# A second staging room for expert weights, a resident routing table, and residual reloads from another queue

## What was changed

Staging and `v` become one area. Loads 0, 1 and 2 use the old room; from 3 on, odd loads use the first 12 tiles of `v`, which are free once the dense tiles 0 to 11 are stored, and a load waits for the splits of the load two before. The rows gathered for the slots and their results move to the last four tiles of `v`. The splits of a run's first slot are taken one matrix at a time, the first at the slot's beginning. The table in HBM is laid out by partition and read once by one DMA. Residual reloads are issued by ScalarE, and not by SyncE. The loop over the slots is unrolled.

```diff
+    def stage(self, l, m):
+        at = 0 if isinstance(l, int) and l < 3 else l % 2 * (MATS * DC * HID)
+        return self.rooms[:, bass.ds(at + m * DC * HID, DC * HID)]
     def load(self, sp, l, expert=None):
+        early = isinstance(l, int) and l < 4
         for m in range(MATS):
-            if not (isinstance(l, int) and l == 0):
-                sp.wait_ge(self.w_lo, l * MATS + (m + 1 - MATS))
+            if not early:
+                sp.wait_ge(self.w_lo, l * MATS + (m + 1 - 2 * MATS))
+                sp.nop().then_inc(self.w_held, 1)
+            elif l in (1, 2):
+                sp.wait_ge(self.w_lo, (l - 1) * MATS + m + 1)
+            if not (early and l == 0):
+                sp.wait_ge(self.landed[m], l * 16)
+                sp.nop().then_inc(self.w_held, 1)
...
-        x, y = room[:, 0:2, :], room[:, 2:4, :]
+        x, y = room[:, TILES - 4:TILES - 2, :], room[:, TILES - 2:, :]
+        LAST = TILES // 4 * 16
-        pairs = sb("pairs", [P, 4, 2], I32)
+        pairs = sb("pairs", [P, SLOTS, 2], I32)
...
+        def steps(body):
+            for n in range(N):
+                body(Step(n))
...  (SyncE)
-                    if a.known and a.n + 1 < TILES:
-                        load_residual(a.n + 1)
+                    if a.n == TILES - 3:
+                        for k in range(TOPK):
+                            sp.wait_ge(sent[k], TILES * 16)
+                        sp.dma_start(pairs[:, :, :], t["table"].rearrange("(p s) w -> p s w", p=P)
+                                     ).then_inc(pairs_in, 16)
-                    if a.routed and a.known and a.at == 0:
+                    if a.n == TILES - 2:
+                        for u in range(1, 4):
+                            sp.wait_ge(stored[u], LAST - 16)
                         weights.load(sp, 3, value(sp, "next", 0, 0, EXPERTS - 1))
...  (GpSimd)
-                            pool.wait_ge(stored[rows.at], 16)
+                            pool.wait_ge(stored[rows.at], LAST)
...  (ScalarE)
+                    if a.n < TILES:
+                        load_residual(a.n)
+                    split = splits(a) if a.routed else None
+                    if split:
+                        act.wait_ge(u_ps, a.n)
+                        act.nop().then_inc(held, 1)
+                        split(0)
                     act.wait_ge(g_ps, a.n + 1)
                     act.activation(sg[:, :], ps_g[:, :], ACT.Silu).then_inc(sg_ok, 1)
                     if a.near(1):
                         x_high(a.near(1))
-                    if a.routed and not (a.known and a.at == 0):
+                    if split:
+                        split(1)
+                    if a.routed and not (a.at == 0):
                         out(a.near(-1))
-                    split(a, (0,))
                     act.wait_ge(h_ps, a.n + 1)
                     act.activation(hh[:, :], ps_h[:, :], ACT.Copy).then_inc(hh_ok, 1)
...
-                    split(a, (1, 2))
+                    if split:
+                        split(2)
...  (routing on VectorE, at the end of place: the row of a pair in the new table)
+        step(dve, TT(flat(part), flat(at_k), low[:, :], ALU.bitwise_and))
+        step(dve, TS(flat(whole), flat(at_k), 1.0 / P, None, ALU.mult))
+        step(dve, TS(flat(turned), flat(part), SLOTS - 1.0 / P, None, ALU.mult))
+        step(dve, TT(flat(plan["row"]), flat(whole), flat(turned), ALU.add))
```

More of the change, by code:

```diff
@@ L866, with __init__ @@
 class Weights:
-    def __init__(self, nc, ctx, t):
+    def __init__(self, nc, ctx, t, rooms):
         self.t = t
+        self.rooms = rooms
+        self.w_held = ctx.enter_context(nc.semaphore("w_held"))
         self.W = ctx.enter_context(nc.sbuf_tensor("W", [P, 2, MATS, 2, DC, HID], F32R))
-        self.stage = ctx.enter_context(nc.sbuf_tensor("stage", [P, MATS, DC * HID], F32))
         self.landed = [ctx.enter_context(nc.semaphore(f"w_landed{m}")) for m in range(MATS)]
@@ L884, in chunk @@
         return self.W[:, bass.ds(l % 2, 1), m, part, c, :].rearrange("p a n -> p (a n)")
+    def stage(self, l, m):
+        at = 0 if isinstance(l, int) and l < 3 else l % 2 * (MATS * DC * HID)
+        return self.rooms[:, bass.ds(at + m * DC * HID, DC * HID)]
     def load(self, sp, l, expert=None):
+        early = isinstance(l, int) and l < 4
         for m in range(MATS):
-            if not (isinstance(l, int) and l == 0):
-                sp.wait_ge(self.w_lo, l * MATS + (m + 1 - MATS))
+            if not early:
[6 more added lines that the diff above has]
+                sp.nop().then_inc(self.w_held, 1)
             src = self.t[("ws1", "wsg", "ws2")[m]] if expert is None else \
                 self.t[("w1", "wg", "w2")[m]][bass.ds(expert, 1), :, :, :].rearrange("a p c n -> p (a c) n")
-            sp.dma_start(self.stage[:, m, :].rearrange("p (c n) -> p c n", c=DC), src).then_inc(self.landed[m], 16)
+            sp.dma_start(self.stage(l, m).rearrange("p (c n) -> p c n", c=DC), src).then_inc(self.landed[m], 16)
     def split_high(self, act, l, m):
         act.wait_ge(self.landed[m], l * 16 + 16)
-        act.activation(self.part(l, m, 0), self.stage[:, m, :], ACT.Copy).then_inc(self.w_hi, 1)
+        act.activation(self.part(l, m, 0), self.stage(l, m), ACT.Copy).then_inc(self.w_hi, 1)
     def split_low(self, dve, l, m):
         dve.wait_ge(self.w_hi, l * MATS + m + 1)
-        dve.tensor_tensor(self.part(l, m, 1), self.stage[:, m, :], self.part(l, m, 0).bitcast(F32),
+        dve.tensor_tensor(self.part(l, m, 1), self.stage(l, m), self.part(l, m, 0).bitcast(F32),
                           ALU.subtract).then_inc(self.w_lo, 1)
@@ L1138, in routing @@
     num_some = sb("num_some", [P, E])
+    at_k = sb("at_k", [P, TOPK, T], I32)
+    part = sb("part", [P, TOPK, T], I32)
+    low = sb("low", [P, TOPK * T], I32)
+    whole = sb("whole", [P, TOPK, T])
+    turned = sb("turned", [P, TOPK, T])
     const_in = sem("const_in")
@@ L1177, in constants @@
                   allow_small_or_imprecise_dtypes=True).then_inc(pset, 1)
+        pool.memset(low[:, :], P - 1).then_inc(pset, 1)
         pool.iota(number[:, :], pattern=[[1, E]], base=0, channel_multiplier=0,
@@ L1181, in constants @@
                   ).then_inc(pset, 1)
-        pool.wait_ge(pset, n + 7)
+        pool.wait_ge(pset, n + 8)
     def exponentials(act):
@@ L1188, in prefixes @@
     def prefixes(pe):
-        pe.wait_ge(pset, 10)
+        pe.wait_ge(pset, 11)
         pe.wait_ge(c, SELECTED)
@@ L1198, in select @@
         dve.wait_ge(const_in, 16)
-        dve.wait_ge(pset, 10)
+        dve.wait_ge(pset, 11)
         step(dve, RED(m1[:, :], logits[:, :, :], AXX, ALU.max))
@@ L1253, in place @@
             step(dve, TT(pos_k[:, k, :, :], is_k[:, k, :, :], pos[:, :, :], ALU.mult))
-            step(dve, RED(plan["row"][:, k, :], pos_k[:, k, :, :], AXX, ALU.add))
+            step(dve, RED(at_k[:, k, :], pos_k[:, k, :, :], AXX, ALU.add))
             step(dve, TT(w_k[:, k, :, :], is_k[:, k, :, :], w[:, :, :], ALU.mult))
@@ L1257, in place @@
                      w_k[:, k, :, :], AXX, ALU.add))
+        flat = lambda a: a[:, :, :].rearrange("p k t -> p (k t)")
+        step(dve, TT(flat(part), flat(at_k), low[:, :], ALU.bitwise_and))
+        step(dve, TS(flat(whole), flat(at_k), 1.0 / P, None, ALU.mult))
+        step(dve, TS(flat(turned), flat(part), SLOTS - 1.0 / P, None, ALU.mult))
+        step(dve, TT(flat(plan["row"]), flat(whole), flat(turned), ALU.add))
         assert count[0] == PLACED
@@ L1297, in routing, with __init__ @@
             "dve": (select, rows, place, runs, loads), "steps": c, "constants_ok": pset}
-SELECTED, PLACED, ROUTED = 13, 45, 67
+SELECTED, PLACED, ROUTED = 13, 49, 71
 class Step:
[L1309 to L1316, removed]
-    def near(self, k):
[L1320 to L1326, removed]
+    def __init__(self, n):
+        self.n, self.routed = n, n >= TILES
+        self.at = n - TILES if self.routed else n
+        self.u = n % 2
+        self.first = n == 0
+    def near(self, k):
+        return Step(self.n + k) if 0 <= self.n + k < TILES + SLOTS else None
 def experts(nc, t, keep, logits, plan, weights):
@@ L1342, in experts @@
         room = keep["q"]
-        x, y = room[:, 0:2, :], room[:, 2:4, :]
+        x, y = room[:, TILES - 4:TILES - 2, :], room[:, TILES - 2:, :]
+        LAST = TILES // 4 * 16
+        assert MATS * DC * HID == (TILES - 4) * D
         sg = sb("sg", [P, HID], F32)
@@ L1349, in experts @@
         hl = sb("hl", [P, HID], F32R)
-        pairs = sb("pairs", [P, 4, 2], I32)
-        pair_in = [sem(f"pair_in{r}") for r in range(4)]
+        pairs = sb("pairs", [P, SLOTS, 2], I32)
+        pairs_in = sem("pairs_in")
         r_in = [sem(f"r_in{u}") for u in range(4)]
@@ L1377, in experts @@
         split_at = {TILES - 6: (0,), TILES - 5: (1,), TILES - 4: (2,)}
[L1379 to L1392, removed]
+        def steps(body):
+            for n in range(N):
+                body(Step(n))
```

(136 more changed lines are left out.)

## The program it belongs to

```python
def _expert_ffn(x, w1, wg, w2):
    return jax.nn.silu(x @ w1) * (x @ wg) @ w2
output = _expert_ffn(x, Ws1, Wsg, Ws2)            # the shared expert, all tokens
gate_probas = jax.nn.softmax(x @ gate_w + gate_b, axis=-1)
_, topk_idxs = jax.lax.top_k(gate_probas + biases, 3)     # 3 of 7 experts
...
for e in range(7):
    w_e = jnp.sum(topk_probas * (topk_idxs == e), axis=-1)
    output = output + _expert_ffn(x, W1[e], Wg[e], W2[e]) * w_e[..., None]
```

## Baseline

| what | value |
| --- | --- |
| time, median of 3 runs | 1293.63 us (1290.66 to 1294.19) |
| profiled execution: its time | 1286.77 us |
| profiled execution: its span, mean granted clock | 1285.0 us, 0.945 |
| PE (TensorE) busy | 1188.8 us, 93% of the span |
| DVE (VectorE) busy | 592.7 us, 46% |
| ACT (ScalarE) busy | 546.0 us, 42% |
| POOL (GpSimd) busy | 381.8 us, 30% |
| DMA `v<-out` (residual reloads), 16 of 256 KB | median 3.7 us from issue to landing |
| DMA `stage<-in_w`, 14 of 1 MB | median 8.0 us |

### Its profile

The page is one execution under the profiler, slowest core; times in us unless marked ns, Lnnn a source line. Parts: engine busy times, 40 slices in busy tenths (PEclk is TensorE's granted clock), DMA queues, the critical chain, the costliest instruction groups (busy, mean ns, idle before and its releaser), DMA issues.

```text
span 1285.0 us, 20564 instructions
## 1 busy us (share of the span) xinstructions
PE 1188.8 (93%) x6136; PEld 841.2 (65%) x6137; DVE 592.7 (46%) x1298; ACT 546.0 (42%) x986; POOL 381.8 (30%) x377
## 2 busy tenths in 40 slices
PE   4698999999999998997998997999989999899995
PEld 3476445445444443886786875888878888788884
DVE  3326687777777873453752545122232222422221
ACT  3462776776776774342221335222242222422221
POOL 7231233333333312111077013222223222323231
PEclk9655999999999998997998998999999999999998
DMA  4720211211211211422167545423253232532322
GB/s 155 19 67 17 50 40 31 64 34 34 63 39 34 58 43 45 162 99 74 41 100 100 163 158 175 122 55 62 52 147 65 50 65 51 145 65 57 57 58 34
DMA packets 66470, 94.80 MB, mean 74 GB/s; under 512 B 25366, under 2 KB 25622, under 8 KB 66276
## 3 DMA queue, kind: packets, MB, share of 16 engines
q1 hardware_dynamic: 52260, 64.98, 20.0%
q0 software_dynamic: 14144, 28.99, 11.9%
HBM read 49.62 MB, written 27.37 MB: 60 GB/s over the span
## 4 chain that ended last, share of the span: by engine, by line
PE 45%; DMA 3%; issue 2%; DVE 2%; ACT 1%; ACTq 1%; DVEq 0%; SPq 0%; POOL 0%; POOLq 0%
PE e_ps_g L46 14%; PE e_ps_y L46 14%; PE e_ps_u L46 13%; DMA v<-out 2%; PE e_ps_h L1555 2%; PE e_ps_x L1518 2%; ACT W L897 1%; ACTq L1396 1%; DVE W L901 0%; DMA out<-v,e_pairs 0%; DVE e_hs L1640 0%; POOL out L1479 0%; SPq L893 0%; DVE e_hl L1647 0%; ACT v L1576 0%
## 5 line engine op out<-in xcount | busy, mean ns | idle before, releaser
L46 PE MATMUL e_ps_g<-W,e_xh 128*128 (+1 forms) x560 | 185.2, 413 | 12.9 <-DVE W L901 8.9
L46 PE MATMUL e_ps_y<-W,e_hh 128*128 (+1 forms) x560 | 180.1, 403 | 10.9 <-DVE e_hl L1647 8.2
L46 PE MATMUL e_ps_u<-W,e_xh 128*128 (+1 forms) x560 | 172.7, 390 | 0.0
L1465 POOL DMA_INDIRECT v<-xn,e_pairs x54 | 62.8, 1162 | 350.3 <-issue 236.1
L723 PEld LDWEIGHTS b_sc_t<-W 97*128 97x128 f32 x384 | 69.2, 192 | 137.5 <-ACT b_e L795 80.7
L1640 DVE TENSOR_TENSOR e_hs<-e_ps_u,e_sg 128x512 f32<-128x512 f32 x70 | 48.4, 691 | 237.6 <-PE e_ps_u L46 237.2
L723 PE MATMUL b_sc_t<-W 97*128 97x512 f32 (+3 forms) x384 | 146.6, 412 | 7.6 <-ACT b_e L795 4.4
L795 ACT ACTIVATE b_e<-b_sc_t 128x512 f32<-128x512 f32 (+3 forms) x256 | 119.6, 486 | 72.0 <-PE b_sc_t L723 69.4
L836 DVE CUSTOM_DVE_ANT_0 b_ring<-b_ring,mask_q 128x128 f32<-128x128 f32 (+3 forms) x256 | 119.0, 516 | 34.2 <-PE b_ring L703 33.0
L46 PEld LDWEIGHTS e_ps_g<-W,e_xh 128*128 128x128 f32 x560 | 103.4, 195 | 33.0 <-issue 14.3
L46 PEld LDWEIGHTS e_ps_y<-W,e_hh 128*128 128x128 f32 x560 | 102.2, 190 | 31.7 <-issue 12.9
(11 more groups left out here) (205 smaller groups left out, 1882.5 us busy)
## 6 DMA issues: line engine op xcount, KB each, us to landing
stage<-in_w SPq DMA_DIRECT2D x14, 1024.0 KB, 8.0
W<-W SPq DMA_DIRECT2D x128, 64.0 KB, 2.0
W<-b_lo SPq DMA_DIRECT2D x128, 64.0 KB, 2.0
stage<-in_wg SPq DMA_DIRECT2D x7, 1024.0 KB, 9.6
out<-c_h SPq DMA_DIRECT2D x16, 256.0 KB, 2.1
xn<-c_xn SPq DMA_DIRECT2D x16, 256.0 KB, 2.0
v<-out SPq DMA_DIRECT2D x16, 256.0 KB, 3.7
out<-v SPq DMA_DIRECT2D x16, 256.0 KB, 4.8
```

The costliest lines, as they stand in the source:

```text
L46: last = pe.matmul(out, l, r, start=(i == 0), stop=(i == len(terms) - 1))
L1465: pool.indirect_dma_start(out=x[:, a.u, :], out_offset=None, in_=t["xn"], in_offset=bass.IndirectOffsetOnAxis(ap=pairs[:, a.r, 0:1], axis= ...
```

## Forecast, written ahead of the run

TensorE was taken to bound the expert stage, with time to regain only at a few idle places. 8 + 21 + 8 - 1 = 36 us off 1293.6 gave 1258 us, range 1247 to 1275.

## Measured

The edit saved 3.1% of the run time.

The kernel after took 1252.67 us (median of 4 runs, 1251.72 to 1255.06), the kernel before 1292.14 us: 39.5 us less. The ratio estimated from the runs is 0.9687, 95% interval 0.9666 to 0.9709 (the two medians alone give 0.9694).

What follows compares the result with a forecast made beforehand.

Steps and rivals of the forecast that it cites:

- The residual's late reload: Dense tiles, 644.86 to 696.87 us: a reload behind 3 MB of weights loses 8.9 us; ScalarE's queue gives about 8 back.
- the pair loads: Routed slots' reads of their pairs: claimed to be off the path, with no time counted for them.
- The first slots: Runs of one slot, 749.18 to 812.65 us: TensorE waits on load and split; 27.0 us lost, two rooms return 21.
- The 5 to 6 us left standing: First slots: new x tiles wait for the last dense stores, the next load behind the last store; 5 to 6 us remain.
- The long runs' starts: Two long runs' starts, the first losing 4.6 us: splits spread over the slot return 8 of 9 us.
- What is added: Routing: four small VectorE operations cost about 1 us.
- The other side: Routed slots: three conditionals per slot and 54 unrolled copies cost 1 us each, 54 us, near 1312 us; slower: 0.04.

## Afterwards

### Why the prediction was right, and where its steps were not

Forecast: 1258 us, 36 off, range 1247 to 1275. Measured: 1252.67, 39.5 off (35.1 between the profiled spans).

**The main cause is where a run's weight splits stand in ScalarE's and VectorE's order.** It is a part of the change that the title doesn't name. In the old kernel the first split stood behind the scaled copy of the slot before's result, which waits for TensorE; now it stands at the slot's beginning. With the splits put back, and all else as in the new kernel, it took 1275.14 us: 22.5 of the 39.5 us come back. But the new places pay only beside the rest of the change: alone, on the old kernel, they cost 11.2 us (1303.12 against 1291.89), since the first split then waits up to 12.43 us for its load ahead of the gate activation. The second room is the smaller part of what that takes: with the new places and the loads timed as for a single room the new kernel took 1260.05 us, so that room and early loads are worth 7.4 of the 39.5. In the trace of the new places alone the late load's place was free at 775.95 us and the load was issued at 787.73, behind SyncE's read of the next pairs, which waits for the output of the slot before. The new kernel reads all pairs once and hasn't this wait. That its absence is what makes the new places pay is read from this trace; no run has put only the reads back.

**The residual's late reload.** Forecast: 8 us back, because on ScalarE's queue it no longer stands behind the weights. The trace gave 8.8 back. The mechanism was half of it. Beside scatters that write neighbouring 8-byte pairs, 1 MB loads took 19.1 us and the scatters 10.4; with the table laid out by partition 8.1 and 2.5. That layout alone took 13.4 us off the old kernel, the other queue alone 11.7, and either one removes TensorE's wait; they don't add up. The prediction put "the pair loads" down as off the path, and was silent on the table's layout. Between the profiled spans the two alone gave 9.7 and 7.3 us, so each is worth about the whole loss.
The Trainium skill, "DMA: Bandwidth & Descriptors", section "Queues, rings and completion order", says that each DMA engine takes turns between the queues that have work; the trace agrees with that rule, as a reload on ScalarE's queue landed in 18.6 us at worst while the weights issued just ahead of it on the other took 22.6; behind them on the same queue it had taken 28.3. Its section "Issuing engines are not separate DMA queues" says that several issuing engines save only the issue time; here the measurement says otherwise, since the reload was issued at the same time in both (661.55 and 661.36 us) and moving the reloads alone took 11.7 us off the kernel.

**The first slots.** Forecast: 27.0 us lost over the first four slots, which are runs of one slot each, and 21 of them back through the second room. This step failed in size: the stretch holds five slots, so only 17.9 were lost, and 17.5 came back. The four slots were counted as product lines in the chain of waits; the chain leaves an engine where another is the last releaser, and one slot was not listed. The cause was wrong too: the prediction had TensorE waiting "on load and split in turn". The split of the second slot started 0.96 us behind the scaled copy of the slot before, waiting for no load. About 5.5 of the 17.9 us were products after a wait: 4.58, 4.54 and 4.60 us instead of 2.75, with a mean granted clock of 0.87 from 760 to 800 us (a mix of 1.2 and 2.4 GHz), and 1.00 in the same stretch after.

**The 5 to 6 us left standing** for the rows that wait for the last dense stores: the wait was there, but covered. It shows once the reloads go back to SyncE: the store goes out at 729.26 us and not at 722.39, TensorE waits 4.8 us for the gathered rows, its next product takes 4.78 us instead of 2.76, and the kernel takes 1259.32 us. So in the new kernel the reload's queue is worth 6.7 us, by clearing SyncE's program order and not by passing the weights.

**The long runs' starts.** Forecast: 8 of 9 us back. The trace gave 8.8, and with the splits put back 8.4 of it was lost again; right in size and cause.

**What is added.** Forecast: 1 us for four VectorE operations. None is seen: the dense tile behind them takes 8.64 us, and took 8.63 before.

**The other side,** conditionals and unrolled code that cost each slot 1 us, a price that stood on no row: an undisturbed slot takes 9.12 us in both kernels.

The sum came out by luck, because the steps' errors nearly cancel and the largest step had both its count and its cause wrong: 3.5 us too much in the first slots, against 0.8 too little at the reload, 0.8 too little at the long runs' starts, 1 for additions that cost nothing, and 0.6 of noise. The traces give 35.6 us; the other 4 between the medians don't show in the profiled executions.

### What to carry to other kernels

Work that waits for a load may be moved ahead of an engine's urgent work only when the load is sure to be there: here the same reordering was worth 22.5 us in the kernel whose loads are issued in time, and cost 11.2 us in the one whose loads stood behind another wait. So look for what the issuing engine waits for ahead of a load, and not only for whether the load has room. Parts of a change are not terms of a sum; two cures of one wait (layout and queue) were each worth all of it. Before losses are read off a chain of waits, count the steps by an operation that occurs once in each, in the timeline of its engine.

### What the runs showed of the hardware that was not expected

A wait of TensorE cost more than its length: the same 6136 instructions were busy 1188.8 us before and 1178.3 after, so some 10 of the 35.1 us between the spans are products that ran slower. From 690 to 700 us, behind the wait for the reload, the granted clock was 0.69 (a mix of 1.2 and 2.4 GHz), and 1.00 in the same stretch after.

A scatter of 128 pairs of 8 bytes landed in a median of 10.4 us where the pairs of one expert lie side by side, and in 2.5 us where they lie 432 bytes apart; 1 MB loads beside them took 19.1 and 8.1 us. The Trainium skill, "DMA: Bandwidth & Descriptors", section "Specifications", says that transfers under 512 bytes are done as read-modify-write; both layouts write 8 bytes at a time, so this alone doesn't tell them apart, and no run here shows what does.
